# Attention scores as four column tiles of 32, in the tiling of the weighted sums, in place of one matmul on the whole array

## The chip, the cores and the metric

The kernel runs on one core of one Trainium2 chip. The metric is the device time of one execution in microseconds; the time shown for a kernel is the median of its runs. Durations of single instructions come from one profiled execution.

## The reference, cut to what matters

A small language-model tower on 4 sequences of 512 tokens with width 192: a hashed embedding with a layer norm, an attention layer, and a feed-forward layer with 8 experts of which each token takes 2. The attention has 12 heads of width 16 and is done twice. The first pass is plain softmax attention. Its projected result is scaled to unit tokens, and a second pass weighs the same values by the similarity of those tokens, with negative similarities masked.

```python
attn = jax.nn.softmax(jnp.einsum('bnd,bmd->bnm', q, k) * scale, axis=-1)
out = jnp.einsum('bnm,bmd->bnd', attn, v)
out = out @ proj_w.T + proj_b
norm = jnp.linalg.norm(out, axis=-1, keepdims=True)
sim_tokens = out / jnp.maximum(norm, EPS)
sim = jnp.einsum('bnd,bmd->bnm', sim_tokens, sim_tokens) * SCRA_SCALING
sim = jnp.where(sim < 0, -jnp.inf, sim)
sim = jax.nn.softmax(sim, axis=-1)
out2 = jnp.einsum('bnm,bmd->bnd', sim, v)
```

There are 48 pairs of sequence and head, each with a 512x512 matrix of scores. The kernel computes each such matrix three times: once to find row maxima, once for the first softmax, and once for the similarities.

## The kernel before, in words

The whole attention part is written out as one list of events (`EVENTS`, made by `schedule()` in lines 64 to 135). Every event has a due time in abstract steps, and each engine walks the same sorted list and does its own share of each event. The order of TensorE's work is therefore exactly the order of the list. Twelve groups of four heads follow each other at a distance of `UG` = 8 steps. In each step of a group two `max_unit`, two `exp_unit` and two `sim_unit` events are due. The `exp_unit` events come `OFF_C` = 11 steps and the `sim_unit` events `OFF_E` = 54 steps behind the `max_unit` events of their group. So in the middle of the list TensorE alternates between a max unit, a sim unit and an exp unit that belong to three different groups.

- A unit is 128 rows of one score matrix by all its 512 columns: a stationary block of 128 columns, a streamed operand of 512, bf16, with a contraction over 96 rows (98 for `exp_unit`, which adds two rows for the maximum). The three matmuls are in lines 1026 (`max_unit`), 1034 (`exp_unit`) and 1041 (`sim_unit`). There are 192 of each kind.
- A unit writes to one of six PSUM slots in turn (`slot(k)`, `RING` = 6). VectorE reduces a `max_unit` to row maxima (line 745). ScalarE takes the exponential of an `exp_unit` or a `sim_unit` (line 596). VectorE masks two `sim_unit` results at once (event `mask`, line 759).
- The weighted sums (event `pv`, lines 973 and 974) are done for the four heads of a group at once. Head i writes its 17 output rows to partitions 32i to 32i+16 of an accumulator bank, so its matmul works in a column tile of 32 columns of the array, and the four heads' tiles lie beside each other. The operands are f32, for which every matmul is recorded as two load and matmul pairs. There are 96 `pv` events with eight recorded matmuls each.
- Between these lie 120 other PSUM units: transposes (lines 998, 1047, 1052), projections (lines 1010, 1018, 1063) and gate logits (line 1073). All of them work on the whole array.
- TensorE reserves a slot by waiting until its last reader has freed it (`wait_consumed`), and signals it as filled with the unit's last matmul (`filled`).
- After the list comes the feed-forward part (lines 1078 to 1149), 39 blocks of 128 tokens each. It contains no scores.

Of the kernel before, what the change touches and what calls it, by code (L numbers as in the profile page):

```python
# [27 lines left out]
P = 128  # L28
# [12 lines left out]
SD = len(Q_PARTS) * D  # L41
# [11 lines left out]
RING = 6  # L53
PRING = 12
XRING = 4
W1W = HID + HID // 2
HB = HC // 2

# [88 lines left out]
def build(nc, ids, table, ln_scale, ln_bias, qkv_wt, qkv_b, proj_wt, proj_b, proj_wt_n, proj_b_n, gate_wt, w1, b1, w2, b2, out):  # L147
    ctx = ExitStack()
    with ctx:
# [36 lines left out]
        def carve(arena, pos, free):  # L186
# [17 lines left out]
        QS = [[carve(arena1, at1, GH * N // 2)[0:SD + 2].bitcast(BF16).rearrange("p (h n) -> p h n", h=GH) if i < 3  # L204
               else late_stacks[4][0:SD + 2].rearrange("p (h n) -> p h n", h=GH) for i in range(SLOTS[0])],
              [sb(f"QS1_{i}", [SD, GH, N], BF16)[:, :, :] for i in range(SLOTS[1])]]
        KS = [[late_stacks[i][0:SD + 2].rearrange("p (h n) -> p h n", h=GH) for i in range(SLOTS[0])],
              [sb(f"KS1_{i}", [SD, GH, N], BF16)[:, :, :] for i in range(SLOTS[1])]]
# [179 lines left out]
        with nc.Block() as block:  # L388
# [562 lines left out]

            @block.tensor
            def _(pe):
                pe.wait_ge(ident_set, 1)
                for kind, args in EVENTS:
                    if kind == "pv":
# [3 lines left out]
                        g, c, ps = args  # L960
# [10 lines left out]
                        for i in range(GH):  # L971
                            n = 2 * UG * g + GH * c + i
                            last = pe.matmul(acc[ps][32 * i:32 * i + VW, :], V[b][:, c, GH * (g % GB) + i, :],  # L973
                                             (P1, P2)[ps][:, n % PRING, :], start=c == 0, stop=c == CT - 1)
# [5 lines left out]
                    s = slot(k)  # L980
                    if k >= RING:
                        wait_consumed(pe, k - RING)
                    if kind in ("x_transpose", "t_transpose", "o_transpose", "gate_transpose"):
                        b, kc = args[0], args[-1]
                        src = O[args[1]] if kind == "o_transpose" else {"x_transpose": X, "t_transpose": T, "gate_transpose": X2}[kind]
                        if kind == "x_transpose":
                            pe.wait_ge(x_ready, b + 1)
                        elif kind == "gate_transpose":
                            pe.wait_ge(x2_ready, b + 1)
                        elif kind == "t_transpose":  # L990
                            pe.wait_ge(t_ready, b + 1)
                        else:
                            for g in range(GB * b, GB * b + GB):
                                wait_consumed(pe, unit("normalise", g, args[1]))

                        width, stride = (2 * GC, GC) if kind == "t_transpose" else (KW, KW)
                        for c in range(CT):
                            last = pe.transpose(s[0:width, c * P:(c + 1) * P], src[:, c, kc * stride:kc * stride + width],  # L998
                                                ident[:, :])
                    elif kind in ("q_proj", "k_proj"):  # L1000
                        b, m = args
                        m0 = C * (kind == "k_proj") + m * GC
                        for kc in range(KC):
                            wait_consumed(pe, unit("x_transpose", b, kc))
                        if b == 0:
                            pe.wait_ge(wqkv_in, 32)
                            pe.wait_ge(consts_set, 1)
                        for kc in range(KC):
                            rows = KW + (kc == 0)
                            last = pe.matmul(s, WQKV[0:rows, kc, m0:m0 + 2 * GC], XT[0:rows, kc, :], start=kc == 0, stop=kc == KC - 1)  # L1010
                    elif kind == "v_proj":
                        b, j = args
                        for kc in range(KC):
                            wait_consumed(pe, unit("x_transpose", b, kc))
                        for c in range(2):
                            for kc in range(KC):
                                rows = KW + (kc == 0)
                                last = pe.matmul(slot_tiles(k)[:, c, :], XT[0:rows, kc, (2 * j + c) * P:(2 * j + c + 1) * P],
                                                 WQKV[0:rows, kc, 2 * C:3 * C], start=kc == 0, stop=kc == KC - 1)
                    elif kind == "max_unit":  # L1020
                        g, q, j = args
                        i, c, sl = (2 * q + j) % GH, q // 2, g % SLOTS[0]
                        if (q, j) == (0, 0):
                            for side in "qk":
                                pe.wait_ge(qk_loaded[side][sl], LOADS * (g // SLOTS[0] + 1))
                        last = pe.matmul(s, QS[0][sl][0:SD, i, c * P:(c + 1) * P], KS[0][sl][0:SD, i, :], start=True, stop=True)  # L1026
                    elif kind == "exp_unit":
                        g, q, j = args
                        i, c, sl = (2 * q + j) % GH, q // 2, g % SLOTS[0]
                        if (g, q, j) == (0, 0, 0):  # L1030
                            pe.wait_ge(stack_ones_set, SLOTS[0])
                        if (q, j) == (0, 0):
                            pe.wait_ge(row_loaded[sl], 32 * (g // SLOTS[0] + 1))
                        last = pe.matmul(s, KS[0][sl][:, i, c * P:(c + 1) * P], QS[0][sl][:, i, :], start=True, stop=True)  # L1034
                    elif kind == "sim_unit":
                        g, q, j = args
                        i, c, sl = (2 * q + j) % GH, q // 2, g % SLOTS[1]
                        if (q, j) == (0, 0):
                            for side in "qk":
                                pe.wait_ge(sim_loaded[side][sl], LOADS * (g // SLOTS[1] + 1))  # L1040
                        last = pe.matmul(s, QS[1][sl][:, i, c * P:(c + 1) * P], KS[1][sl][:, i, :], start=True, stop=True)  # L1041
                    elif kind == "max_row":
                        g, = args
                        for q in range(UG - 2, UG):
                            for j in range(2):
                                wait_consumed(pe, unit("max_unit", g, q, j))
                        last = pe.transpose(s[0:4 * GH, 0:P], MX[:, g % 2, :], ident[:, :])
                    elif kind == "normalise":
                        g, ps = args
                        pe.wait_ge(acc_saved[ps], g + 1)  # L1050
                        for c in range(CT):
                            last = pe.transpose(s[:, c * P:(c + 1) * P], ACCS[:, ps, c * P:(c + 1) * P], ident[:, :])  # L1052
                    elif kind in ("proj_norm", "proj_out"):
                        b, j = args
                        norm = kind == "proj_norm"
                        for kc in range(KC):
                            wait_consumed(pe, unit("o_transpose", b, int(not norm), kc))
                        if b == 0:
                            pe.wait_ge(pw_in, 64)
                        for c in range(2):  # L1060
                            for kc in range(KC):
                                rows = KW + (kc == 0)
                                last = pe.matmul(slot_tiles(k)[:, c, :], OT[0:rows, kc, (2 * j + c) * P:(2 * j + c + 1) * P],  # L1063
                                                 (PWN if norm else PW)[0:rows, kc, :], start=kc == 0, stop=kc == KC - 1)
                    elif kind == "gate_logits":
                        b, = args
                        for kc in range(KC):
                            wait_consumed(pe, unit("gate_transpose", b, kc))
                        if b == 0:
                            pe.wait_ge(gt_in, 16)  # L1070
                        for c in range(CT):
                            for kc in range(KC):
                                last = pe.matmul(s[:, c * E:(c + 1) * E], OT[0:KW, kc, c * P:(c + 1) * P], GT[:, kc, :],
                                                 start=kc == 0, stop=kc == KC - 1)
# [10 lines left out]
                for q in range(NQ):  # L1085
                    pe.wait_ge(row_ready, q + 1)
                    last = pe.matmul(psum[:, 2, 0:2 * NBLK], oh_row[q // HQ][:, q % HQ, :], tag[:, q, :, :].rearrange("p s j -> p (s j)"),
                                     start=q == 0, stop=q == NQ - 1)
# [92 lines left out]
```

## Time and profile before

| | us |
|---|---|
| median of 3 runs | 647.12 |
| the runs | 647.12, 639.49, 647.45 |
| profiled execution, its own time | 639.4 |
| span of the profiled execution | 637.6 |
| TensorE busy in that span | 538.5 |
| VectorE busy | 430.0 |
| ScalarE busy | 341.5 |
| GpSimd busy | 231.6 |

The span goes from the first to the last recorded instruction; what lies around it is 1.8 us. Busy time is the time covered by at least one instruction of an engine, so matmuls that overlap are counted once. A matmul's recorded duration includes the way through the array, and it is longer than the distance to the next one; the rate is read from the starts.

### The profile page before, as it was taken

To read this page: it belongs to the slowest core of one execution; us is meant where nothing else is said; L and a number is where in the kernel's file an instruction comes from. 1 tells how busy PE (TensorE), PEld (TensorE's weight loads), DVE (VectorE), ACT (ScalarE), POOL (GpSimd) and SP (SyncE) were. 2 spreads that over 40 slices of the span, in tenths; PEclk is the share of its full clock that TensorE was granted. 3 is DMA by queue.
4 is the path that set the end of the run, shared out by engine and by line. 5 is a ranking of instruction groups with operands and counts; after the bars stand their busy time and mean duration, and the time that the engine had idled before them with its cause. 6 is when DMAs were issued, how large, how long until landed. Compare 5 with 4: busy or idle time off the path is not lost.

```text
span 637.6 us, 11853 instructions
## 1 busy us (share of the span) xinstructions
PE 538.5 (84%) x3480; PEld 322.5 (51%) x3481; DVE 430.0 (67%) x859; ACT 341.5 (54%) x795; POOL 231.6 (36%) x281
## 2 busy tenths in 40 slices
PE   0658799988999899999998878426999999999990
PEld 0323323433344233533353332415999999999990
DVE  3489987888798999897678987376643434343420
ACT  1132676677788888788977856210333333334340
POOL 6860430417052150103113110003356666656541
PEclk9977999999999999999998999755999999999996
DMA  4182052135534180312333369822133232333321
GB/s 117 45 116 37 25 86 36 30 72 87 64 52 91 22 129 10 65 45 52 50 71 83 54 158 255 265 89 92 18 58 50 51 49 51 48 52 47 54 33 13
DMA packets 40562, 45.00 MB, mean 71 GB/s; under 512 B 10404, under 2 KB 34854, under 8 KB 40519
## 3 DMA queue, kind: packets, MB, share of 16 engines
q0 software_dynamic: 12864, 19.97, 18.5%
q1 hardware_dynamic: 27654, 24.52, 17.6%
q8 instruction: 20, 0.33, 0.2%
q14 instruction: 24, 0.19, 0.1%
HBM read 17.88 MB, written 7.60 MB: 40 GB/s over the span
## 4 chain that ended last, share of the span: by engine, by line
PE 63%; DVE 18%; issue 8%; DMA 6%; ACT 3%; POOL 0%; SPq 0%; POOLq 0%; DVEq 0%; ACTq 0%
PE psum L1121 11%; PE psum L973 10%; PE psum L1105 7%; DVE MX L745 5%; PE psum L1034 5%; PE psum L1010 5%; PE psum L1110 5%; PE psum L1041 4%; PE psum L1026 4%; DVE arena L759 4%; DMA result<-T,slot_dest 4%; PE psum L1063 3%; PE psum L998 2%; PE psum L1052 1%; ACT arena L596 1%
## 5 line engine op out<-in xcount | busy, mean ns | idle before, releaser
L596 ACT ACTIVATE arena<-psum 128x512 f32<-128x512 f32 x384 | 206.9, 615 | 42.5 <-PE psum L1034 27.5
L632 ACT ACTIVATE arena<-psum,b_sb 128x128 f32<-128x128 f32 x234 | 64.6, 375 | 127.2 <-PE psum L1110 127.2
L745 DVE TENSOR_REDUCE MX<-psum 128x1 f32<-128x512 f32 x192 | 123.4, 681 | 8.1 <-PE psum L1026 7.9
L759 DVE SCALAR_TENSOR_TENSOR arena<-arena 128x1024 f32<-128x1024 f32 x96 | 120.4, 1266 | 11.9 <-ACT arena L596 11.5
L973 PE MATMUL psum<-arena 128*17 128x512 f32 x768 | 102.0, 604 | 5.7 <-DVE arena L759 5.7
L511 POOL DMA_INDIRECT result<-T,slot_dest x39 | 68.6, 1759 | 73.8 <-DMA result<-T,slot_dest 50.9
L1121 PE MATMUL psum<-arena 128*128 x468 | 86.3, 335 | 0.0
L369 POOL DMA_DIRECT2D KS<-arena x72 | 36.8, 512 | 118.1 <-PE psum L1041 58.9
L1121 PEld LDWEIGHTS psum<-arena 128*128 128x128 f32 x468 | 75.0, 190 | 4.7
L1026 PE MATMUL psum<-late_stacks,arena 96*128 96x512 bf16 x144 | 57.5, 409 | 12.2 <-DMA late_stacks<-arena 7.3
L1041 PE MATMUL psum<-KS,QS 96*128 96x512 bf16 x192 | 66.4, 386 | 1.0 <-issue 0.5
L494 POOL DMA_INDIRECT xg_sb<-x_rows,slot_token x39 | 39.0, 1000 | 76.5 <-DVE slot_token L880 64.9
L937 DVE TENSOR_TENSOR T<-psum,arena 128x192 f32<-128x192 f32 x39 | 14.0, 358 | 77.7 <-PE psum L1121 76.9
L1105 PE MATMUL psum<-OT,arena 128*128 128x128 f32 x468 | 60.2, 280 | 0.9 <-DVE OT L925 0.9
L1034 PE MATMUL psum<-arena,late_stacks 98*128 98x512 bf16 x144 | 55.2, 384 | 3.7 <-DVE MX L745 2.1
L1105 PEld LDWEIGHTS psum<-OT,arena 128*128 128x128 f32 x468 | 56.6, 196 | 1.5 <-DVE OT L925 1.5
L360 POOL TENSOR_TENSOR arena<-arena 128x512 bf16<-128x512 f32 x20 | 25.1, 1256 | 79.5 <-ACT arena L548 79.5
L369 POOL DMA_DIRECT2D late_stacks<-arena x72 | 37.0, 518 | 42.2 <-PE psum L1034 39.3
L921 DVE COPY arena<-arena 128x1152 f32 x39 | 29.6, 760 | 24.0 <-issue 23.5
L1034 PEld LDWEIGHTS psum<-arena,late_stacks 98*128 98x128 bf16 x144 | 14.0, 97 | 57.1 <-issue 32.1
L1110 PE MATMUL psum<-OT,arena 64*128 64x128 f32 x468 | 37.3, 293 | 0.0
L998 PE MATMUL psum<-ident,X 128*96 128x128 f32 x64 | 13.0, 349 | 26.0 <-DVE X L678 26.0
(175 smaller groups left out, 643.0 us busy)
## 6 DMA issues: line engine op xcount, KB each, us to landing
late_stacks<-arena POOLq DMA_DIRECT2D x72, 64.0 KB, 4.3
QS<-arena SPq DMA_DIRECT2D x72, 64.0 KB, 3.6
KS<-arena POOLq DMA_DIRECT2D x72, 64.0 KB, 3.6
arena<-w SPq DMA_DIRECT2D x8, 576.0 KB, 8.1
arena<-arena SPq DMA_DIRECT2D x54, 64.0 KB, 4.4
arena<-w SPq DMA_DIRECT2D x8, 384.0 KB, 6.0
x_rows<-X SPq DMA_DIRECT2D x4, 384.0 KB, 2.5
result<-H SPq DMA_DIRECT2D x4, 384.0 KB, 3.1
```

Of the source, the lines that this page charges most:

```text
L369: eng.dma_start(dst[g % SLOTS[ps]][r * D:(r + 1) * D, :, :].rearrange("d h n -> d (h n)"), part_rows(role + parts[r], g % GB)).then_inc(do ...
L511: pool.indirect_dma_start(out, bass.IndirectOffsetOnAxis(ap=slot_dest[:, j:j + 1], axis=0), Y[j % 2], None, compute_op=ALU.add).then_inc(s ...
L596: act.activation((P1, P2)[ps][:, n % PRING, :], s, ACT.Exp, scale=(QSCALE, SIM_SCALE)[ps]).then_inc(done, 1)
L745: dve.tensor_reduce(MX[:, g % 2, CT * i + c:CT * i + c + 1], slot(k), AX_X, ALU.max).then_inc(freed[k % RING], 1)
L759: dve.scalar_tensor_tensor(p, p, 1.0, p, ALU.is_ge, ALU.mult).then_inc(masked, 1)
L973: last = pe.matmul(acc[ps][32 * i:32 * i + VW, :], V[b][:, c, GH * (g % GB) + i, :], (P1, P2)[ps][:, n % PRING, :], start=c == 0, stop=c = ...
L1026: last = pe.matmul(s, QS[0][sl][0:SD, i, c * P:(c + 1) * P], KS[0][sl][0:SD, i, :], start=True, stop=True)
L1034: last = pe.matmul(s, KS[0][sl][:, i, c * P:(c + 1) * P], QS[0][sl][:, i, :], start=True, stop=True)
L1041: last = pe.matmul(s, QS[1][sl][:, i, c * P:(c + 1) * P], KS[1][sl][:, i, :], start=True, stop=True)
L1105: pe.matmul(hid_ps[i][hc], W1S[i][:, hc * P:(hc + 1) * P], XGT[i][:, 0, :], start=hc % HB == 0, stop=False, skip_group_check=True)
L1110: last = pe.matmul(hid_ps[i][HB * h + m], W1S[i][half, HID + m * P:HID + (m + 1) * P], XGT[i][half, 1, :], start=False, stop=True, skip_gr ...
L1121: last = pe.matmul(y_ps[i], HT[i][:, hc, :], w2_sb[:, bass.ds(e, 1), hc, :].rearrange("p o d -> p (o d)"), start=hc == 0, stop=hc == HC - 1)
```

## The change

Each score matmul is replaced by four. Matmul r of the four takes 32 of the 128 stationary columns and writes partitions 32r to 32r+31 of the same PSUM slot. All four stream the same 512 columns. The result, its place, the slots, the waits ahead of a unit and the single signal behind it stay as they are. The same helper serves all three kinds of unit.

```diff
+COLS = 32
...
+                def scores(s, keep, stream, c):
+
+                    for r in range(P // COLS):
+                        last = pe.matmul(s[r * COLS:(r + 1) * COLS, :], keep[:, c * P + r * COLS:c * P + (r + 1) * COLS], stream,
+                                         start=True, stop=True)
+                    return last
+
...
-                        last = pe.matmul(s, QS[0][sl][0:SD, i, c * P:(c + 1) * P], KS[0][sl][0:SD, i, :], start=True, stop=True)
+                        last = scores(s, QS[0][sl][0:SD, i, :], KS[0][sl][0:SD, i, :], c)
...
-                        last = pe.matmul(s, KS[0][sl][:, i, c * P:(c + 1) * P], QS[0][sl][:, i, :], start=True, stop=True)
+                        last = scores(s, KS[0][sl][:, i, :], QS[0][sl][:, i, :], c)
...
-                        last = pe.matmul(s, QS[1][sl][:, i, c * P:(c + 1) * P], KS[1][sl][:, i, :], start=True, stop=True)
+                        last = scores(s, QS[1][sl][:, i, :], KS[1][sl][:, i, :], c)
```

## Rows read from the trace of the kernel before

**Rows 1.** The page: busy time, granted clock in 40 slices.

```profile
PE 538.5 (84%) x3480; PEld 322.5 (51%) x3481; DVE 430.0 (67%) x859; ACT 341.5 (54%) x795; POOL 231.6 (36%) x281
...
PEclk9977999999999999999998999755999999999996
```

**Rows 2.** The chain that ended last, 40 to 400 us, share by line.

```profile
by line: PE psum L973 18.4%; DVE MX L745 9.6%; PE psum L1034 9.3%; PE psum L1041 7.8%; PE psum L1026 7.4%; DVE arena L759 6.3%; PE psum L1010 5.8%; issue 5.8%; PE psum L1063 4.8%; PE psum L998 3.1%; PE psum L1052 2.5%; ACT arena L596 2.2%; 
```

**Rows 3.** Stretches: us, then PE, PEld, DVE, ACT, POOL busy (instructions), clock, DMA, GB/s.

```profile
40.00:60.00 20.00, 14.23 (x36) 5.09 (x37) 19.08 (x47) 2.55 (x6) 4.89 (x10) 0.60 0.66 75
...
160.00:180.00 20.00, 19.90 (x96) 7.14 (x95) 16.24 (x21) 15.32 (x32) 2.31 (x2) 1.00 0.39 49
180.00:200.00 20.00, 20.00 (x125) 10.57 (x122) 17.18 (x22) 17.05 (x36) 8.46 (x14) 1.00 0.48 73
...
220.00:240.00 20.00, 19.55 (x117) 6.06 (x113) 19.93 (x28) 17.16 (x35) 11.11 (x20) 1.00 0.74 117
240.00:260.00 20.00, 20.00 (x126) 8.46 (x125) 18.16 (x29) 15.79 (x32) 2.67 (x6) 1.00 0.10 22
...
300.00:320.00 20.00, 20.00 (x131) 5.61 (x123) 13.32 (x14) 19.75 (x42) 3.62 (x8) 1.00 0.36 59
```

**Rows 4.** TensorE's matmuls in order of time, 194 to 201 us.

```profile
193.93 0.27 PE L1047 MATMUL psum<-ident,MX 128*16 128x128 f32 x1
194.04 0.38 PE L1026 MATMUL psum<-late_stacks,arena 96*128 96x512 bf16 x1
...
196.22 0.38 PE L1041 MATMUL psum<-KS,QS 96*128 96x512 bf16 x1
196.53 1.05 PE L973 MATMUL psum<-arena 128*17 128x512 f32 x8
197.51 0.39 PE L1034 MATMUL psum<-arena,late_stacks 98*128 98x512 bf16 x1
...
198.39 1.47 PE L1063 MATMUL psum<-PWN,OT 97*128 97x192 f32 x8
199.70 0.38 PE L1026 MATMUL psum<-late_stacks,arena 96*128 96x512 bf16 x1
199.91 0.38 PE L1041 MATMUL psum<-KS,QS 96*128 96x512 bf16 x1
200.13 0.60 PE L1052 MATMUL psum<-ident,arena 128*128 128x128 f32 x4
200.66 0.62 PE L973 MATMUL psum<-arena 128*17 128x512 f32 x4
```

**Rows 5.** TensorE's weight loads in order of time, 221 to 224 us.

```profile
221.66 0.13 PEld L973 LDWEIGHTS psum<-arena 128*17 128x17 f32 x8 [0.34 <-issue]
...
223.77 0.10 PEld L1034 LDWEIGHTS psum<-late_stacks 98*128 98x128 bf16 x1
```

**Rows 6.** The chain in order of time: start us, us, what.

```profile
59.20 1.72 PE psum L1010 x4
...
450.41 1.73 PE psum L1130 x32
```

**Rows 7.** Groups of TensorE's loads: busy us, mean ns, idle time before.

```profile
L973 PEld LDWEIGHTS psum<-arena 128*17 128x17 f32 x768 | 12.8, 96 | 42.8 <-issue 28.2 <-DVE arena L759 11.3 <-ACT arena L596 2.5
```

**Rows 8.** Who waited for whom: us in total, times, longest us.

```profile
ACT arena L596 <- PE psum L1034: 27.5, 45, 2.2
...
ACT arena L596 <- PE psum L1041: 14.5, 26, 1.2
...
DVE MX L745 <- PE psum L1026: 7.9, 15, 1.3
```

## The prediction, made before the changed kernel was run

> **What bounds the kernel now.** Read the busy time first, then the chain, then the stretches. TensorE is busy for 538.5 of 637.6 us, more than any other engine [rows 1]. The scores all lie before 400 us, so the chain is asked for 40 to 400 us alone: the TensorE lines named there add up to 18.4 + 9.3 + 7.8 + 7.4 + 5.8 + 4.8 + 3.1 + 2.5 = 59.1%, and VectorE's two (row maxima and mask) to 15.9% [rows 2]. I take 0.6 as the share of a TensorE saving or cost, spread evenly over this part, that reaches the end. The stretches show the same: from 160 to 200, 240 to 260 and 300 to 320 us TensorE is busy for 19.9 to 20.0 of 20 us, but from 220 to 240 us VectorE has 19.93, and from 40 to 60 us it has 19.08 against 14.23 [rows 3]. TensorE paces more of the attention than any other engine, with VectorE close behind.
>
> Now look at the starts of the matmuls around a weighted sum [rows 4]. Scores follow each other after 0.21 to 0.22 us (199.70, 199.91, and the transposes at 200.13). But from the score at 196.22 to the weighted sum at 196.53 it is 0.31 us, 0.09 more. A weighted sum is eight matmuls in two rounds of four tiles. One round of 512 f32 columns on the whole array takes 1.72 / 4 = 0.43 us [rows 6]; two rounds are 0.86, and from 196.53 to the next score at 197.51 it is 0.98, so 0.12 more, of which 0.02 is the stagger of the four tiles (below). Entering from whole-array transposes shows it too: the last of the four at 200.13 starts 0.60 - 0.27 = 0.33 later, at 200.46, its 128 columns take 0.11 (193.93 to 194.04), and the weighted sum starts at 200.66 instead of 200.57. So each passage between whole array and column tiles leaves TensorE empty for 0.09 to 0.10 us. No such hole stands between two kinds of whole-array work, whether the type changes or not (199.91 to 200.13).
>
> The Trainium skill, "TensorEngine Tiling (Array Packing)", section Key Properties, says that a change of tiling mode, not of tile alone, drains TensorE. The trace agrees, with the 0.09 us above. That rule is why this change looks good at first sight.
>
> **The change part by part.**
>
> Passages removed. I count neighbours in TensorE's order, which is the order of the event list. Now there are 190 passages, all beside a weighted sum: 170 to or from a score (68 weighted sum to exp, 64 sim to weighted sum, 20 max to weighted sum, 18 weighted sum to sim) and 20 to or from other whole-array work. The 170 go: 170 x 0.093 = 15.8 us of TensorE time.
>
> Passages added. The 120 other whole-array units stay on the whole array. The transposes of the maxima, 16 stationary columns wide, show no hole either (193.93 to 194.04 [rows 4]), so they count as whole array. These units stand almost singly between scores. Today they cost no passage (198.39: eight matmuls at 0.16, then the score at 199.70, 1.31 after the first, no hole). After the change each run of them is entered and left across a passage: 210 in all, of which 190 are new. 190 x 0.093 = 17.7 us. The net is 20 passages more, +1.9 us of TensorE time, x 0.6 = +1.1 us.
>
> Where they lie matters as much. In the four full stretches (160 to 200, 240 to 260, 300 to 320 us) I count 53 passages now and 51 after; from 220 to 240 us 15 and 6, but VectorE has no room there. From 40 to 80 us it is 4 and 21, where VectorE is the slower one. Of the 190 present places, 175 have TensorE back to back; of the 210 new ones 187 do. By this count the net is 12, +1.1 us before the 0.6. Between -1 and +2 us is what this part can give.
>
> Streaming. A score streamed 512 bf16 columns once; now four tiles stream them at the same time. No row shows bf16 in column tiles. The nearest is the weighted sum: from first to last start of its eight matmuls it is 1.05 - 0.60 = 0.45 us, less 0.02 of stagger, 0.43, which is the whole-array round (1.72 / 4 [rows 6]). So a round of four tiles costs what one whole-array matmul does, with at most 0.015 us more within the rounding. I take 0. The bound above is 576 x 0.015 = 8.6 us, x 0.6 = +5.2 us.  Below nothing it can't go: the same 512 columns pass.
>
> Weight loads. Per score, four loads of 32 columns replace one of 128. A load record is 96 ns for 17 columns [rows 7] and 0.10 us for 128 [rows 5], so most of it is latency; and the eight loads of a weighted sum together take 0.13 us [rows 5], so they start (0.13 - 0.096) / 7 = 5 ns apart. Four loads are then done in 0.12 us, behind the 0.21 us of the stream of the score before. I take 0. What they cost if they did not overlap is a rival below.
>
> The Trainium skill, same page, section Gotcha 2: Feature Incompatibilities, speaks against the change: column tiling excludes Fast Weight Load. "TensorE: Matmul & The Clock Gate", section LDWEIGHTS, gives columns / 1.2 as the ns of a plain load, so 27 ns for 32 columns and 107 for four, still behind 0.21 us; by this rule the sum would stay as it is. No row shows a 32-column load.
>
> Instructions. A score goes from 2 instructions to 8, 3456 more in all. The fastest the trace shows is 32 pairs in 1.73 us, 27 ns an instruction [rows 6]; that is an upper bound on the price, since each pair there also streams 117 columns. Eight at 27 ns are 0.216 us, just the time of a score, and the 16 of a weighted sum take 0.43 of 0.98 us, so a step of six scores and one weighted sum has (48 + 16) x 0.027 = 1.73 us of instructions beside 6 x 0.215 + 0.86 = 2.15 us of streaming. Hidden, with a fifth to spare.
>
> Latency. The last tile starts behind the first by three times 5 to 7 ns, 0.02 us, so each score is complete that much later. It counts only where the reader waits for that very score: 45 + 26 waits of ScalarE and 15 of VectorE [rows 8], 86 x 0.02 = 1.7 us, of which I let +0.5 reach the end. The six slots in turn cover it elsewhere.
>
> Nothing else moves: same slots, waits, signals, DMAs, and no score after 420 us. The clock is at 1.00 in the full stretches, and 0.60 from 40 to 60 us, where VectorE paces [rows 3]; I leave it out.
>
> The sum: 1.1 + 0 + 0 + 0 + 0.5 = +1.6 us on 639.4, so 641.0, or x 1.0025. The median shown is 647.12, and the runs fall on two levels, 639.5 and 647.1 to 647.5, with the profiled execution on the lower. Scaled, the two levels become 641 and 649; which one a median falls on this profile can't tell. I put the number between them, at 645.
>
> **The rivals.**
>
> A, faster: the 170 passages go, and the 190 new ones cost nothing, because the units beside them wait for a slot or a reader anyway. Then 170 x 0.093 = 15.8 us of TensorE time go, x 0.6 = 9.5 us: 629.9, -1.5%; if TensorE paced all of it, 623.6, -2.5%. For it: VectorE is nearly full beside TensorE. Against: 187 of the new places are back to back now. Chance 0.13, of which a little over half lies beyond 2%.
>
> B, a small loss: each round of tiles costs 0.015 us more, +5.2 us, with the net of passages 646.8 (+1.2%) on the profiled scale. Chance 0.17.
>
> C, slower than before: the four loads come one behind the other and pace the scores. It decides from 0.215 / 4 = 54 ns a load on. At 70 ns a score takes 0.28 us, 576 x 0.065 = 37 us, x 0.6 = +22: 663 (+3.7%); at the 97 ns of today's load 0.39 us, +100 us of TensorE time, which would then pace everything: some 730. The same price and the same point stand for the sequencer (27 ns an instruction is the point, and the bound shown sits on it). For it: the bound has no margin in a row of six scores without a weighted sum, and no row shows 32-column bf16 loads. Against: eight loads in 0.13 us. Chance 0.12.
>
> That the tiles are not set up as tiles (four matmuls one after another on the whole array, 4 x 0.215 a score) is 370 us more. The weighted sums get their tiles by where they write, and so would the scores; 0.02.
>
> My forecast, no measurable change: 0.56.
>
> **How the numbers follow.** About 2% is what a measurement of this kernel can tell from no change. Faster by over 2% is a bit over half of A: 0.08. Slower by over 2% is C and the failed set-up: 0.14, less a little for loads just over the point, plus a little for B on the upper level: 0.14. Within 2%: 0.78. The range reaches from A on the lower level, 630, to B with some loads showing on the upper level, 660. The likeliest case's own range is 638 to 652.
>
> **What would show it right or wrong.** In the changed kernel, score to weighted sum should be 0.21 to 0.22 apart and the first score behind a weighted sum some 0.88 after its start (0.98 now); score to projection and back should each show a new hole of 0.09; scores should follow each other at 0.215. TensorE's busy time between 40 and 400 us should change by less than 5 us. If scores stand 0.23 apart, B; from 0.25 on, C. If score to transpose shows no hole, the count of passages is wrong and A gains.

## The result, and the profile after

The changed kernel takes 662.09 us, the median of 4 runs (656.62 to 665.70), against 643.61 for the kernel before in the same comparison. The ratio is 1.028, with an interval of 1.017 to 1.039. So it is slower by more than noise, where I had forecast no measurable change, and just outside the range; whether it is slower by more than 2% the interval leaves open. The profiled execution took 661.98 us, with a span of 660.2 against 637.6. In 39 further runs the kernel before took 639.1 to 639.7 us where its mean granted clock (a share of 2.4 GHz, over the span) was 0.942 to 0.945, and 647.1 to 649.0 where it was 0.925 to 0.928; its profiled execution, at 0.943, is of the first kind, so the two traces lie 22.6 us apart and the medians 18.5.

Start with the three things I said would show each step. TensorE's matmuls after the change, in order of time (the changed line numbers: scores L959, weighted sums L982, projections L1019, L1027 and L1072):

```profile
200.02 0.39 PE L959 MATMUL psum<-KS,QS 96*32 96x512 bf16 x4
200.24 1.03 PE L982 MATMUL psum<-arena 128*17 128x512 f32 x8
201.10 0.39 PE L959 MATMUL psum<-arena,late_stacks 98*32 98x512 bf16 x4
201.32 0.39 PE L959 MATMUL psum<-late_stacks 96*32 96x512 bf16 x4
201.54 0.39 PE L959 MATMUL psum<-KS,QS 96*32 96x512 bf16 x4
201.75 0.39 PE L959 MATMUL psum<-arena,late_stacks 98*32 98x512 bf16 x4
202.07 1.57 PE L1027 MATMUL psum<-arena 97*128 97x192 f32 x8
203.57 0.40 PE L959 MATMUL psum<-late_stacks 96*32 96x512 bf16 x4
```

Scores follow each other after 0.21 to 0.22 us, as on the whole array: streaming, loads and instructions cost nothing here. From a score to the weighted sum it is now 0.22 (it was 0.31 [rows 4]), and from the weighted sum to the next score 0.86 (it was 0.98). From the score at 201.75 to the projection at 202.07 it is 0.32, the new hole of 0.10. All of that came as forecast. Two things did not. TensorE's busy time between 40 and 400 us went from 326.26 to 332.42 us, 6.2 more where I had said under 5. And the projection's own eight matmuls take 1.50 us up to the next score, where they took 1.31 before [rows 4, 198.39 to 199.70]. The hole on the way out is 0.09 of that; 0.10 are left over.

These 0.10 show in the weight loads of the same stretch, first after, then before (the projection at 198.39 [rows 4]):

```profile
202.07 1.28 PEld L1027 LDWEIGHTS psum<-arena 97*128 97x128 f32 x8 [0.43 <-issue]
```

```profile
198.18 1.39 PEld L1063 LDWEIGHTS psum<-PWN,OT 97*128 97x128 f32 x8
```

The first load of the projection starts at 202.07, together with its first matmul. Before, the first load started at 198.18, 0.21 ahead of its matmul, beside the last score. Across a passage nothing is loaded ahead: at all 175 passages from unit 150 of TensorE's list on, the first load of the new unit starts at most 0.03 us before its first matmul. The f32 load of 128 columns (0.19 us) then stands in the open.

None of this is worth 23 us. The stretches are (us, then PE, PEld, DVE, ACT, POOL busy with instructions, clock, DMA, GB/s); first after, then before:

```profile
40.00:60.00 20.00, 13.63 (x83) 4.41 (x84) 18.97 (x50) 2.46 (x7) 5.98 (x12) 0.52 0.71 82
60.00:80.00 20.00, 20.00 (x69) 5.97 (x68) 7.83 (x17) 6.98 (x14) 3.32 (x3) 0.50 0.01 4
80.00:100.00 20.00, 19.64 (x181) 9.23 (x183) 15.82 (x35) 10.89 (x23) 7.36 (x14) 0.70 0.21 50
100.00:120.00 20.00, 18.59 (x250) 7.26 (x242) 17.94 (x40) 14.68 (x28) 3.08 (x6) 1.00 0.51 70
```

```profile
60.00:80.00 20.00, 16.51 (x74) 7.20 (x73) 18.39 (x43) 12.33 (x25) 7.58 (x10) 1.00 0.08 25
80.00:100.00 20.00, 18.82 (x106) 5.50 (x103) 17.68 (x36) 14.53 (x30) 6.15 (x12) 1.00 0.65 96
```

From 60 to 80 us TensorE was granted 1.2 GHz (0.50) instead of 2.4 (1.00), while it was recorded busy for 20.00 of 20 us. VectorE, which had paced this stretch with 18.39 us of work, fell to 7.83: it now waits. In the trace's clock record (which gives each stretch at either level) the clock is low from 40.8 us for 51.2 us; before it was low from 38.8 us for 17.1. The chain in order of time shows what that costs (after, then before):

```profile
51.52 5.99 DVE MX L746 x10
58.56 3.71 PE psum L1019 x4
63.25 3.71 PE psum L1019 x4
67.51 3.71 PE psum L1019 x4
```

```profile
123.98 1.92 PE psum L1019 x4
...
138.42 1.50 PE psum L1027 x8
```

```profile
57.05 1.72 PE psum L1010 x4
59.20 1.72 PE psum L1010 x4
61.14 1.72 PE psum L1010 x4
```

The same projection block takes 3.71 us at the low clock, 1.92 at the full clock after the change, and took 1.72 before.

Since the order of TensorE's units is the same in both kernels, the start of the n-th unit can be compared (us, read from the two traces; unit 60 is an exp unit behind the first weighted sum, 150 a query projection of the third batch, 780 near the last score):

| unit | before | after | difference |
|---|---|---|---|
| 23 | 52.9 | 54.0 | 1.1 |
| 60 | 75.4 | 91.6 | 16.2 |
| 150 | 108.8 | 123.9 | 15.2 |
| 300 | 178.1 | 195.4 | 17.3 |
| 480 | 247.2 | 265.3 | 18.2 |
| 660 | 324.0 | 344.9 | 20.9 |
| 780 | 394.0 | 416.3 | 22.3 |
| last of the list | 413.2 | 435.5 | 22.3 |

15.1 us are lost between units 23 and 60, and 7.1 more between 150 and 780. These are two losses, and the runs had to explain both.

### The profile page after: what moved, and what is told of

Same layout as the page of the kernel before. It is cut to its first block, busy times and chain, and to the rows that moved or that the text cites. A ratio compares the mean times of both kernels' runs of the same rounds, so it can differ in the third digit from the quotient of the medians.

```text
span 660.2 us, 15309 instructions
## 1 busy us (share of the span) xinstructions
PE 562.7 (85%) x5208; PEld 336.0 (51%) x5209; DVE 430.3 (65%) x859; ACT 346.0 (52%) x795; POOL 230.6 (35%) x281
## 4 chain that ended last, share of the span: by engine, by line
PE 60%; DVE 17%; issue 8%; DMA 7%; ACT 3%; SPq 2%; POOL 0%; POOLq 0%; ACTq 0%; DVEq 0%
PE psum L959 12%; PE psum L1130 11%; PE psum L1114 7%; PE psum L982 7%; PE psum L1019 6%; DVE MX L746 5%; DVE arena L760 5%; PE psum L1119 5%; DMA result<-T,slot_dest 3%; PE psum L1072 3%; PE psum L1007 3%; ACT arena L597 2%; PE psum L1027 2%; SPq L434 2%; PE psum L1061 1%
## 5 line engine op out<-in xcount | busy, mean ns | idle before, releaser
L982 PE MATMUL psum<-arena 128*17 128x512 f32 x768 | 101.6, 603 | 6.2 <-DVE arena L760 6.0
L512 POOL DMA_INDIRECT result<-T,slot_dest x39 | 67.1, 1721 | 75.4 <-DMA result<-T,slot_dest 52.5
L959 PE MATMUL psum<-late_stacks,arena 96*32 96x512 bf16 x576 | 62.9, 436 | 13.3 <-DMA late_stacks<-arena 7.2
L959 PE MATMUL psum<-KS,QS 96*32 96x512 bf16 x768 | 68.3, 386 | 0.8 <-DMA QS<-arena 0.7
L959 PE MATMUL psum<-arena,late_stacks 98*32 98x512 bf16 x576 | 59.5, 401 | 2.9 <-DMA arena<-MRM 2.2
L959 PEld LDWEIGHTS psum<-late_stacks,arena 96*32 96x32 bf16 x576 | 15.9, 100 | 56.5 <-issue 31.5
L1019 PE MATMUL psum<-arena 97*128 97x512 f32 (+1 forms) x64 | 41.4, 789 | 0.7 <-issue 0.7
L959 PE MATMUL psum<-late_stacks 96*32 96x512 bf16 (+1 forms) x384 | 38.2, 385 | 2.3 <-DVE MX L746 1.7
```

What stands on the lines that cost most here:

```text
L512: pool.indirect_dma_start(out, bass.IndirectOffsetOnAxis(ap=slot_dest[:, j:j + 1], axis=0), Y[j % 2], None, compute_op=ALU.add).then_inc(s ...
L959: last = pe.matmul(s[r * COLS:(r + 1) * COLS, :], keep[:, c * P + r * COLS:c * P + (r + 1) * COLS], stream, start=True, stop=True)
```

## The experiments

The theories after the result: the early loss is the clock, kept low by something in the first 150 units; the rest is passages. Rivals: a price per tiled score, or luck with the clock. In most kernels each score asks a function `tiled`, with `i` its place in TensorE's order; where it says no, the score is one whole-array matmul. The 39 runs of before beside them (7, 13 and 19) took 639.1 to 649.0 us, with medians of 645.70, 645.38 and 645.44.

**Half of the list each.** First tiles only from unit 150 on (`e1_late`), then only ahead of it (`e2_early`).

```diff
-    return True
+    return i >= 150
```

> Scores on the whole array in the first 150 of TensorE's 792 units, in column tiles from there on (194 passages against 190 before and 210 in the change). Theory clock: what the change lost is mostly the longer stretch at 1.2 GHz early on (51.2 us against 17.1), which tiled scores or their passages ahead of unit 150 cause. Then that stretch is about 17 us again and the time is 16 us under that of the change, some 646 to 650. Rival price per tiled score: 461 of 576 scores are tiled still, so 461/576 of the loss of about 18 us stays, 658. Rival chance: the early stretch is long or short by luck, whatever this part holds.

```diff
-    return True
+    return i < 150
```

> The complement: column tiles in the first 150 units alone, whole array behind them. Theory clock: the stretch at 1.2 GHz stays at about 51 us and the time is some 15 us above before, 658 to 661. Rival price per tiled score: 115 of 576 scores, +4 us, 647. Rival chance: no fixed relation to this part.

Measured: late 656.77 us, ratio 1.017 (1.011 to 1.023); early 658.64 us, 1.020 (1.014 to 1.026). The stretches of the early one (PE busy, clock, DMA, GB/s):

```profile
40.00:60.00 20.00, 14.01 (x83) 0.51 0.68 79
60.00:80.00 20.00, 20.00 (x70) 0.50 0.01 4
80.00:100.00 20.00, 19.65 (x188) 0.71 0.24 52
```

It is the change's picture again. Its units stand 15.8 us behind before at unit 60 and exactly 14.9 at each landmark from 300 to 780: nothing more is lost once the scores are whole. The late one has the low clock for 20.5 us, stands 4.0 us behind at unit 150 and 12.4 at 780, so it loses 8.4 us in its tiled part. By the clock theory it should have been 646 to 650; a price per tiled score gave 658 for it, but 647 for the early one, which took 658.64. So the clock theory was right on the first part and said too little of the second. Up to unit 150 the late one is the kernel before, instruction for instruction, and its trace has 20.5 us of low clock there and 3.4 more from 75 us on. So its 4.0 us there are the spread of the kernel before itself, and of the 15.2 us that the change stands behind at unit 150, about 11 are left to the tiling when it is set against this trace. (Both were also granted the low clock for 51.2 us at the end of the attention, where before and the change had 37.5, which added 4.7 us behind the last score. Four later kernels show it too, whatever part of their scores is tiled.)

**Passages or tiles.** All scores stay tiled and the projections are tiled as well, so that fewer passages are left.

```diff
-  last = pe.matmul(s, WQKV[0:rows, kc, m0:m0 + 2 * GC], XT[0:rows, kc, :], start=kc == 0, stop=kc == KC - 1)
+  for r in range(P // COLS):
+      last = pe.matmul(s[r * COLS:(r + 1) * COLS, :], WQKV[0:rows, kc, m0 + r * COLS:m0 + (r + 1) * COLS],
+                       XT[0:rows, kc, :], start=kc == 0, stop=kc == KC - 1)
...
```

> All scores in column tiles and the projections (attention input and output) in column tiles of 32 too, so that 148 passages are left, 21 of them in the first 150 units (20 before, 35 in the change). If the holes at the passages around the early projections keep the clock low, the stretch at 1.2 GHz is about 17 us again and the time about 640 to 645. If it is the tiled matmuls themselves that keep it low, the stretch is as long as in the change or longer, and only passages are saved: 62 x 0.093 x 0.6 = 3.5 us, so about 656 to 660.

Measured: 648.15 us, 1.005 (0.998 to 1.011), no difference from before that can be told. It is 3 us above what the clock theory gave (640 to 645) and far below the 656 to 660 of its rival. The clock came back after 23.9 us:

```profile
60.00:80.00 20.00, 17.95 (x236) 0.91 0.08 25
80.00:100.00 20.00, 17.42 (x250) 1.00 0.46 74
```

All 576 scores are tiled and nearly all the loss is gone. That ends the price per tiled score. With the projections' passages the late loss went as well: from unit 150 to 780 this kernel loses 1.4 us, where the change lost 7.1.

**Tiles without passages.** Only the 15 max units ahead of the second batch's transposes are tiled.

```diff
-    return True
+    return i < 23
```

> Column tiles only in the 15 max units ahead of the second batch's first transpose (all within 44 to 53 us, paced by VectorE), whole array in all other scores: 1 more passage than before. If tiled matmuls by themselves keep the clock at 1.2 GHz, the low stretch is well beyond 24 us again (towards the 51 us of the change) and the time some 655 to 660. If the passages between projections and scores do it, it is 17 to 24 us long as before and the time 640 to 648.

Measured: 647.43 us over 10 runs, 1.000 (0.995 to 1.005). The low clock lasted 20.5 us, as in the late one. Tiled scores ahead of the projections do not hold it down; that tiled scores among them don't either is shown by the kernel with tiled projections.

**Passages without tiled scores.** Scores stay whole, and behind some of them a tiny matmul rewrites a corner in a column tile.

```diff
     last = pe.matmul(s, keep[:, c * P:(c + 1) * P], stream, start=True, stop=True)
+    if 23 <= PLACE[(kind, args)] < 60 and (...):
+        last = pe.matmul(s[P - COLS:P, 0:8], keep[:, (c + 1) * P - COLS:(c + 1) * P], stream[:, 0:8],
+                         start=True, stop=True)
```

> All scores on the whole array. Behind 13 of them, those beside a transpose or projection between TensorE's units 23 and 60, one matmul of 32 stationary by 8 streamed columns writes a corner of the same result again, in a column tile: a passage in and one out each, without a tiled score. If the holes at passages keep the clock at 1.2 GHz, the low stretch is about 50 us again and the time some 655 to 660. If tiled scores do it, it stays at 17 to 24 us and the holes add at most 26 x 0.1 = 3 us, 645 to 650.

The second version touches every score of a longer part (`if 23 <= PLACE[(kind, args)] < 75:`).

> All scores on the whole array, with the small column-tile matmul behind every score of units 23 to 74 (40 of them, 80 passages) in place of 13. If holes at passages keep the clock at 1.2 GHz, more of them keep it there at least as long as the 37 us that 26 gave, 50 us or more, and the time is 660 or above (80 x 0.1 = 8 us of holes plus the clock). If tiled scores are needed for the full effect, the low time stays at about 37 us or less and the time at about 655 to 660.

Measured: 654.76 us, 1.016 (1.007 to 1.025), and 658.44 us, 1.022 (1.012 to 1.031). The stretches of the first and of the second:

```profile
60.00:80.00 20.00, 18.49 (x52) 0.76 0.03 11
80.00:100.00 20.00, 19.80 (x94) 0.81 0.43 70
```

```profile
60.00:80.00 20.00, 20.00 (x42) 0.56 0.01 4
80.00:100.00 20.00, 19.21 (x91) 0.83 0.13 39
```

Early low time is 27.3 + 10.2 us (it came back and was lost again) with 26 passages put in, and 37.5 + 6.8 with 80 in the touched part (4 are there before). So passages lengthen it without a single tiled score, but even 80 did not give the 51.2 us of the change. The first expectation (about 50) and the second (50 or more) were both too high. What the second run gave, 37.5 + 6.8 us and 658.44, is nearer to what its expectation had named for the case that tiled scores are needed for the full effect (about 37 us, 655 to 660). In lost time it is not less than the change, though: it stands 17.4 us behind before at unit 150, against 15.2, with the touches' own matmuls and holes in it.

**The same place, from both sides.** First the change with the 27 scores of units 23 to 59 put back on the whole array, then those 27 alone in tiles.

```diff
-    return True
+    return not 23 <= i < 60
```

> The change, with the scores of TensorE's units 23 to 59 alone (27 scores among the second batch's projections) on the whole array: 3 passages there against 18. If what is done in this stretch keeps the clock low, 27 scores put back give back some 10 to 12 us: a low stretch of 17 to 24 us, about 648 to 652, the rest being the late passages. If the loss is spread over all tiled scores, it stays at about 660.

```diff
-    return True
+    return 23 <= i < 60
```

> The complement: only the 27 scores of units 23 to 59 in column tiles. By the clock theory these 27 alone (16 passages more than before) bring a low stretch of some 50 us and most of the loss, 655 to 660; by a price per tiled score, 27/576 of 18 us, under 1 us, 646.

Measured: 655.15 us over 10 runs, 1.014 (1.009 to 1.019), against 659.85 us, 1.024 (1.017 to 1.032). The stretches of the second:

```profile
40.00:60.00 20.00, 14.88 (x40) 0.50 0.64 75
60.00:80.00 20.00, 20.00 (x72) 0.50 0.01 5
80.00:100.00 20.00, 19.78 (x118) 0.76 0.31 60
```

Twenty-seven of 576 scores, put in tiles among the projections, bring back the whole 51.2 us of low clock, and at unit 60 14.9 us more than at unit 23. Its 659.85 us lie in the expected 655 to 660. Putting the same 27 back brings the low clock to 20.5 us and 3.4 more from 75 us on, as in the late one. That kernel was slower than its expected 648 to 652, and again the surplus is late: 5.0 us behind before at unit 150, 15.6 at unit 780. Its trace is of a run of 660.23 us, 5 above the median, and may overstate the late part.

**Does it only start from a low clock?** The change, with the first 15 max units issued twice.

```diff
-  for r in range(P // COLS):
+  for r in [*range(P // COLS)] * (2 if PLACE[(kind, args)] < 23 else 1):
```

> The change, with each of the first 15 max units issued twice (the same values written again), so that TensorE has little idle time from 44 to 53 us. If the clock stays low only because TensorE idles while VectorE paces it there, it rises before the projections start at 58 us, and the loss of about 15 us is gone but for a few us of the double work, 645 to 652. If it is what happens between 58 and 90 us that keeps it low, nothing is gained, 660 to 666.

Measured: 660.92 us (649.45 to 665.55), 1.015 (1.000 to 1.029), a scatter too wide for a verdict from the times. The trace is of the run of 662.71 us (PE busy, clock, DMA, GB/s; then matmuls in order of time):

```profile
48.00:52.00 4.00, 3.66 (x64) 0.94 0.95 118
52.00:56.00 4.00, 3.07 (x32) 1.00 0.01 1
56.00:60.00 4.00, 3.25 (x13) 0.84 0.01 1
60.00:64.00 4.00, 4.00 (x12) 0.50 0.02 5
```

```profile
56.75 0.27 PE L1069 MATMUL psum<-ident,MX 128*16 128x128 f32 x1 [1.49 <-DVE MX L756]
56.95 0.40 PE L972 MATMUL psum<-late_stacks,arena 96*32 96x512 bf16 x4
57.28 2.43 PE L1032 MATMUL psum<-arena 97*128 97x512 f32 x4
```

The double work raised the clock at 48.4 us, and it fell back at 58.7 for 30.7 us, through the projections and their passages. What took it away is not shown: only the first projection had begun by then, at 57.28, and ahead of it TensorE had stood idle for 1.49 us. In the kernel before, the idle time at the same place was 0.89 us, and the clock, back since 55.9, stayed. Nor does it happen in every run. The run of 649.45 us has a mean clock of 0.949 against 0.921 in the profiled one, which is about 66 us at the low level against 104 (an estimate: twice what is missing to 1, times the span), so a low stretch of 30.7 us can hardly have been in it. A clock regained ahead of this stretch can be lost again, as in the trace, and can be kept, as in that run.

**Another tile width.** Two tiles of 64 per score.

```diff
-COLS = 32
+COLS = 64
```

> The change with two column tiles of 64 per score in place of four of 32. This is a tiling of its own, so the scores pass to the weighted sums again (190 passages, as before) and also to all other work (210): up to 400 - 11 x 2 passages in all, some 180 more than in the change at 0.093 x 0.6: +10 us on the change, about 672. If four instructions per score were what costs, two would cost less and it would be faster than the change.

Measured: 676.05 us, 1.049 (1.039 to 1.058), slowest of all, with a third tiling beside the weighted sums' own. Fewer instructions per score did not help. This agrees with passages as the price; its early clock was low for 51.2 us too.

**Versions that avoid passages.** First a score is tiled only between two weighted sums.

```diff
-    return True
+    return beside(i, -1) == "pv" and beside(i, 1) == "pv"
```

> A score is put in column tiles only where both its nearest neighbours that are no scores are weighted sums (196 of 576), so a passage stands only where a weighted sum and other whole-array work really alternate: 118 passages, 12 of them in the first 150 units. Passages at 0.093 us and a share of 0.6 give 72 x 0.093 x 0.6 = 4 us less than before, about 639 against 643.6, if the early clock is as before. If tiled matmuls early on hold the clock down whatever their passages, some of the 15 us comes back and it is no faster than before.

Then the projections are tiled too, with scores whole only next to transposes and the gate.

```diff
-    return True
+    return i >= 23 and beside(i, -1) not in WHOLE and beside(i, 1) not in WHOLE
```

> Projections in column tiles from the start, and a score in column tiles where neither nearest neighbour is a transpose or the gate's logits: 100 passages in all, 13 of them in the first 150 units. If passages past the early stretch are worth 0.093 x 0.6 each, it is 90 x 0.056 = 5 us faster than before, about 640. If TensorE's late room is not what ends these stretches (removing 72 passages in the earlier version left the later part within 1 us of before), it stays within 3 us of before.

Measured: 642.87 us, 0.996 (0.989 to 1.004), and 640.48 us over 10 runs, 0.996 (0.991 to 1.001). Their expectations were about 639 and about 640; neither can be told from before. In the trace of the second the units run ahead of before by 0.3 us at unit 150 and by 3.2 at unit 780; at the last unit of the list it is 0.3 behind again, with the low clock at the end of the attention at 47.8 us where before had 37.5. Taking 90 of 190 passages away frees 90 x 0.093 = 8 us of TensorE time, and in this one trace some third of that arrives by unit 780. That VectorE has the next claim where weighted sums are dense [rows 3] would explain it, and is not shown.

## Why the prediction was wrong

What held: the hole at a passage (0.09 to 0.10 us), its two places at a weighted sum, that it reappears at the projections, that a score in four tiles streams at the rate of one matmul, and that four loads and eight instructions hide. Rivals B (a dearer round) and C (loads or sequencer in the way) are both out: scores stand 0.21 to 0.22 apart. Rival A is out too, since the holes at the projections were paid.

What failed, in the order of its size:

- "The clock is at 1.00 in the full stretches, and 0.60 from 40 to 60 us, where VectorE paces [rows 3]; I leave it out." This is the step that failed. I priced it at nothing, and it was worth 15.1 of the 22.6 us in span (about 11 against the trace of the late kernel, which is whole there). I had counted 4 passages from 40 to 80 us now and 21 after, and set them aside because VectorE paces there. From 60 to 80 us VectorE is the slower engine only at the full clock (18.39 us against 16.51); at 1.2 GHz TensorE is busy for 20.00 of 20 us and VectorE for 7.83. The runs show that those passages among the second batch's projections are what makes the difference (27 scores alone bring it, 27 put back take it away, all 576 without the passages don't bring it).
- The price of a passage. I took 0.093 us each, from the weighted sums. Into a projection it is 0.10 plus another 0.10 for an f32 load that can no longer run ahead (1.31 to 1.50 and 1.72 to 1.92 us a block, of which 0.09 is the passage out). The event list enters a projection from a score or weighted sum 25 times behind unit 150: 25 x 0.10 = 2.5 us that the sum lacked. Tiling the projections took the late loss from 7.1 to 1.4 us, which lies within what the traces of the five kernels with whole scores there show (-1.7 to 2.5).
- One share of 0.6 for gains and costs alike. Behind unit 150 the passages are nearly as many as before (175 against 170), yet 7.1 us are lost. By part: from unit 300 to 360 passages rise from 14 to 19 and 0.9 us is lost; from 360 to 480 they fall from 32 to 16 and nothing is gained (within 0.1 us). They were added where TensorE paces, and taken away where VectorE does. I wrote down that imbalance for 220 to 240 us and then didn't let it change the sum. A third short dip of the clock late in the attention (3.4 us; before had two) belongs to the 7.1 us as well, for at most 1.7 us, half its length.

One sum of the prediction is off without bearing on this: rival B, 5.2 us on top of the 1.6 of the forecast, is 646.2 and not 646.8.

The Trainium skill's rule that a change of tiling mode drains TensorE ("TensorEngine Tiling (Array Packing)", Key Properties) agrees with the holes in both traces, at 0.09 to 0.10 us. On the clock the Trainium skill says in "TensorE: Matmul & The Clock Gate", Part 1, that the default is throttled and activity releases it. The doubled scores agree: busier, and the clock rose. The change's profile has 20.00 of 20 us busy at half the clock from 60 to 80 us, so a full row of recorded busy time did not release it there.

What stays open: why passages beside projections count so much for the clock. Passages with whole scores gave 37 to 44 us of low clock, passages with tiled scores 51, tiled scores with few passages 17 to 24, whole scores without touches 17 to 20. So passages are enough to lengthen it and tiled scores alone aren't, but whether tiled scores add something of their own when passages are there, or whether the load exposed at each entry does, was not separated: the touches open the same holes and expose the same loads. Luck is excluded as the main cause: the mean clock was 0.906 to 0.923 in the 4 runs of the change and 0.905 to 0.915 in the 4 with the 27 tiled scores, and 0.925 to 0.945 in all 39 runs of before.

## What to carry to other kernels

Before changing how one kind of matmul is tiled, list the neighbours in TensorE's order and count the passages by stretch, in both directions: a tiling shared with one neighbour is a new border to all others, dearest where an f32 load stood hidden ahead. Where the profile shows the clock low, don't call the stretch free because another engine paces it; ask whether TensorE still has room at half its rate, and whether the change puts passages into its stream just where the clock has to be regained. A gain on an engine counts only where it paces, and costs may all lie there, so sum by stretch with signs and not with one share.

## What was not expected of the hardware

- TensorE at 1.2 GHz with 20.00 of 20 us recorded busy, through 30 us of projections and scores, until 92.0 us. And in the kernel with doubled scores the clock lost at 58.7 us that had been regained at 48.4, in the profiled run.
- bf16 scores and f32 weighted sums in the same column tiling follow without any gap: 0.86 us for two rounds of 0.43, with the next score's loads already done.
